# Part of q and k spread on chip, 64-row scores, attention by query halves with the experts woven in, one table of PSUM banks, layer 1 weights with the mean taken out, six fillers

### What is the reference?

```python
x = L0_attn_x                                   # (8, 512, 128) float32
xn = _layernorm(x)
s = mamba2_block_and_mlp(xn)                    # 4 heads of 64, state 64, conv 4, exact-gelu MLP 512
h = xn + attention(rms(xn)*ln1_w, wq, wk, wv, wo)    # 16 heads of 8, softmax over 512 keys
g = silu(h + moe(rms(h)*ln2_w))
x = x + s * g
xn = _layernorm(x)
q, k, v = xn@Wq + bq, xn@Wk + bk, xn@Wv + bv    # 16 heads of 8
s = (l2norm(q) . l2norm(k) / n**sigmoid(m)) @ v @ Wo + bo      # no softmax
g = silu(routed_ffn(xn))
x = x + s * g

def moe(x):                                     # 8 experts of 256, top 2 of gate logits
    for e in range(8):
        h = silu(x @ w1[e].T) * (x @ w3[e].T)
        out = out + h @ w2[e].T * we[:, None]   # every expert on every token, we = 0 where not picked

def routed_ffn(x):                              # 8 experts of 512, one per token
    aff = x @ centroids.T
    e = argmax(aff); alpha = sigmoid(aff[e])
    h = relu((layernorm(x)*ln_g[e] + ln_b[e]) @ w1[e].T + b1[e])
    return alpha * (x + h @ w2[e].T + b2[e]) + (1 - alpha) * x
```

### Which lines change?

- The rows of the first three of eight pairs of heads (`NPE = 3`) are made on the chip: selection matrices of zeros and ones (`pack_s`, a new table) multiply the parts, three matmuls each for q and k and pair, and ScalarE and VectorE copy the result into `qx` and `kx`. The other five pairs still go through DRAM.
- `kx` holds no zeros any more. A score matmul contracts over 64 rows, and the two heads of a pair are two matmuls, on rows 0 to 63 and rows 64 to 127, issued one behind the other into two banks.
- The attention is done for the first half of the queries and then for the second; the projection, the norm and the gate are done by halves too (strand t), and the first half's experts stand amid the second half's attention. The first eight half-experts take silu through tanh and one more VectorE operation.
- One table, `BANKS`, gives every use of PSUM its bank, and what each waits for.
- Layer 1's weights are multiplied by (I - 1/D) once, so that affinity and q, k, v are computed from the transposed residual itself, and the scale is applied afterwards. Layer 1's attention is a strand of its own (c), placed in the routed experts.
- Fillers: six pairs of matmuls at the front, none elsewhere.

```diff
-WEAVE = """aaaaaaaaaaaassssssaaasaasasaaaasmmsmmmammmsmmsmmmsmmsmsmsmmmamamamsmmmmmsmamamamammaamamamasmsmaamamamamamaasmam
-asmaamaamamasamamamaasmmsamamaamaaamamamamsammssaammamaasamsmamaasamaamaaasasaaaaaasaaaaaaaaaaaasaaasaaaaasaasas
-assaseaeeaaeeeeeeeeeeeeeeeeeeeeeeeeeeeleeleeeeeeleeeeleeleeeeeelfelfllfflflfflflfffffffffflffllffflfflffffflfflf
-ffffffffffffffflfffffffffffff"""
+WEAVE = """bbbbbbbbbsssssssssbsbmsmmmbssmmmsmsmsssmsmamamamaamsmmaaamamaammmsaamaaaamammsamamamaasmamaamamaamaasasmssaaaast
+asmtasaaaaasatmsasasmmeeetmseteeeeeeasaeaaaeaeeaeaasseaeetssteessestesseetteeeeeeeeeeeleeeeleeeeelelelleellllffl
+lffflflcffffcffffffffffffffffffffffffcfffffffcfffcfff"""
+
+BANKS = """0000000123456012345601243650124136540123651406234510263541603217564201365432605143620453163210643521706241350461
+2345601236045123604152306472135064210364521306542301654235740162354016230516243051624350162430516243051243065214
+3056214305621430562143056214305621430562135632405312640531264053126053124"""
...
+            def spread(p):
+                pe.wait_ge(S["sel_in"], 16 if p == 0 else 32)
+                for n in range(2):
+                    to = bank_free(("spread", p, n))
+                    for a in range(3):
+                        if p == 0 and a < 2:
+                            pe.wait_ge(S["q12"], 2 * a + n + 1)
+                        elif p == 0:
+                            pe.wait_ge(S["q3"], n + 1)
+                        ins = mmul(to[:, :], sel[:, 6 * p + 3 * n + a, :], part[:, n, a, :], start=(a == 0), stop=(a == 2))
+                    ins.then_inc(S["sp_ps"], 1)
...
+            def max_score(n):
+                G, at = divmod(n, GH)
+                H, p2 = divmod(G, NG)
+                pl, jj = divmod(at, JH)
+                p, j = 2 * p2 + pl, JH * H + jj
+                if p < NPE:
+                    pe.wait_ge(S["sp_q"], p + 1)
+                    pe.wait_ge(S["sp_k"], p + 1)
+                else:
+                    pe.wait_ge(S["qk_load"], 16 * 4)
+                to = [bank_free(("max", n, r)) for r in range(2)]
+                for r in range(2):
+                    mmul(to[r][:, :], chunk(pair_rows(qx, p, r), j), pair_rows(kx, p, r), start=True, stop=True
+                         ).then_inc(S["mx_ps"], 1)
...
+            def score(n):
+                v, pl = divmod(n, 2)
+                G, kk = divmod(v, 2)
+                H, g = divmod(G, NG)
+                p = 2 * g + pl
+                if n % 4 == 0:
+                    pe.wait_ge(S["m_load"], 32 * (G + 1))
+                to = [bank_free(("score", n, r)) for r in range(2)]
+                for k in range(2):
+                    for r in range(2):
+                        ins = mmul(to[r][:, k * TH:(k + 1) * TH], chunk(pair_rows(kx, p, r), 2 * kk + k),
+                                   pair_rows(qx, p, r)[:, TH * H:TH * (H + 1)], start=True, stop=True)
+                        if k:
+                            ins.then_inc(S["sc_ps"], 1)
...
             def up(u):
+                sa = sas[:, u % 2, :]
                 dve.wait_ge(S["sa"], u + 1)
+                if u < E:
+                    V.scalar_tensor_tensor(sa, sa, 1.0, bank(("gate", u))[:, :], ALU.add, ALU.mult
+                                           ).then_inc(S["sg"], 1)
...
+                    V.scalar_tensor_tensor(hids[:, u % 4, :], sa, 0.5, bank(("up", u))[:, :], ALU.mult, ALU.mult
+                                           ).then_inc(S["hid"], 1)
+                else:
+                    V.tensor_tensor(hids[:, u % 4, :], sa, bank(("up", u))[:, :], ALU.mult).then_inc(S["hid"], 1)
...
+                elif step == "tables":
+
+                    pe.wait_ge(S["wc"], 1)
+                    pe.wait_ge(loaded["c"], 16 * (NM + 1))
+                    to = bank_free("wc")
+                    mmul(to[:, 0:3 * D], mm[:, :], C["wqkv"], start=True, stop=True)
+                    mmul(to[:, 3 * D:3 * D + E], mm[:, :], C["centT"], start=True, stop=True).then_inc(S["wc_ps"], 1)
...
+            def affinity(h):
+                pe.wait_ge(S["x2"], h + 1)
+                turn(bank_free(("turn x2", h)), x2[:, JH * h:JH * (h + 1), :]).then_inc(S["tr_x2"], 1)
+                pe.wait_ge(S["x2T"], h + 1)
...
```

More of the change, by code:

```diff
@@ L90 @@
+2345601236045123604152306472135064210364521306542301654235740162354016230516243051624350162430516243051243065214
+3056214305621430562143056214305621430562135632405312640531264053126053124"""
+O_BANK = 7
 CP = -(-sum(PACK_C.values()) // NM)
+FRONT = 6
 def strands():
-    a = [("a", "stats")] + [("keep front", i) for i in range(6)] + [("a", "norm")]
-    a += [("keep front", i) for i in range(6, 9)] + [("a", "q, k, v")] + [("keep front", i) for i in range(9, 21)]
-    a += [("score", i) for i in range(GH)]
@@ L98, in strands @@
[L98 to L107, removed]
+    b = [("b", "stats")] + [("keep front", n) for n in range(FRONT)] + [("b", "norm"), ("b", "q, k, v")] + [("spread", p) for p in range(NPE)]
@@ L108, in strands @@
     m = []
     for g in range(NM):
-        m += [("max", n) for n in range(GM * NT * g, GM * NT * (g + 1))] + [("turn max", g)]
-    s = [("s", "dt")] + [("in", c) for c in range(3)] + [("s", "softplus"), ("s", "z")]
+        m += [("max", n) for n in range(GH * g, GH * (g + 1))] + [("turn max", g)]
+    a = []
+    for v in range(4 * NG):
+        a += [("score", 2 * v), ("score", 2 * v + 1)]
+        if v:
+            a.append(("values", v - 1))
+            if v % 4 == 0:
+                a.append(("outputs", v // 4 - 1))
+        if v % 4 == 2 and v > 4:
+            a.append(("turn out", v // 4 - 1))
@@ L112, in strands @@
+    a += [("values", 4 * NG - 1), ("outputs", NG - 1), ("turn out", NG - 1)]
+    t = [(step, h) for h in range(NH) for step in ("turn att", "att out", "norm 3", "logits", "top two")]
+    s = [("s", "dt")] + [("in", c) for c in range(3)] + [("s", "softplus")] + [("z", k) for k in range(2)]
     s += [("conv", c) for c in range(3)] + [("s", "rates"), ("s", "decays")]
@@ L117, in strands @@
     s += [("squares", NT - 1)] + [("s", step) for step in ("turn y", "mamba out", "norm 2", "bias 2")]
-    s += [("s", "tables")] + [("mlp up", c) for c in range(4)] + [("s", "mlp down")]
-    e = [("keep experts", i) for i in range(3)]
+    s += [("s", "tables")] + [("mlp up", c) for c in range(4)] + [("mlp down", h) for h in range(NH)]
+    e = []
     for u in range(NH * E):
@@ L126, in strands @@
     for h in range(NH):
[L127 to L136, removed]
-        f += {E - OV: [("spill", 0)], E - OV + 1: [("f", "diagonal"), ("spill", 1)],
[L138 to L145, removed]
+        l += [(step, h) for step in ("silu 0", "residual", "affinity", "norms", "weights", "q, k, v", "bias 2")]
+    f = [("f", "ranks"), ("sort", 0)]
+    for b_ in range(NB):
+        if b_ + 1 < EARLY:
+            f += [("sort", b_ + 1)] + (b_ == 0) * [("f", "places")]
+        elif b_ == EARLY or b_ > EARLY and b_ % NT == 0:
+            f.append(("turn xs", b_ // NT))
+        f += {E - OV: [("spill", 0)], E - OV + 1: [("f", "diagonal"), ("spill", 1)],
+              E - OV + 2: [("spill", 2)], E: [("f", "rows")]}.get(b_, [])
+        f += [("ffn up", b_)]
+        if b_ >= E:
+            f.append(("place", b_ - E))
+        if b_:
+            f.append(("ffn down", b_ - 1))
+        if b_ > E:
+            f.append(("spill back", b_ - 1 - E))
     f += [("ffn down", NB - 1), ("spill back", OV - 1)]
@@ L148, in strands @@
     f += [(step, h) for step in ("back", "output") for h in range(NH)]
-    return {"a": a, "m": m, "s": s, "e": e, "l": l, "f": f}
+    c = [("l", step) for step in ("lengths", "inverse lengths", "v.k", "v.k.o", "attention out")]
+    return {"b": b, "m": m, "a": a, "t": t, "s": s, "e": e, "l": l, "f": f, "c": c}
 def order():
@@ L157, in order, with outer, bank_uses @@
     return [every[k].pop(0) for k in weave]
-def build(nc, x, pack_f, pack_a, pack_b, pack_c, b2, out):
+def outer(v):
+    return ("O", v // 4)
+def bank_uses(step):
+    kind, n = step
+    if kind == "keep front":
+        return [(step, None, 0)]
+    if step == ("b", "norm"):
+        return [("un", "hA", 1)]
+    if step == ("b", "q, k, v"):
+        return [(("q", 0), "r1", 1), (("q", 1), "r1", 2), ("v", "vext", 1)]
+    if kind == "spread":
+        return [(("spread", n, 0), "sp_q", n + 1), (("spread", n, 1), "sp_k", n + 1)]
+    if kind == "max":
+        return [(("max", n, r), "mx", 2 * n + r + 1) for r in range(2)]
+    if kind == "turn max":
+        return [(step, "mr", n + 1)]
+    if kind == "score":
+        return [(("score", n, r), "ex", 2 * n + r + 1) for r in range(2)]
+    if kind == "values":
+        return [(outer(n), "oc", n // 4 + 1)] if n % 4 == 0 else []
+    if kind == "turn out":
+        return [(step, "att", n + 1)]
+    if kind == "turn att":
+        return [(step, "attT", n + 1)]
+    if kind == "att out":
+        return [(step, "ms3", n + 1)]
+    if kind == "norm 3":
```

(202 more changed lines are left out.)

825 lines of the change are left out of this document (374 added, 451 removed).

### What did one profiled run look like?

How to read it: one execution, slowest core, us unless ns; L and a number is a source line. 1 busy time by engine, 2 the same in 40 slices (tenths; PEclk the granted TensorE clock), 3 DMA queues, 4 the chain that set the end, 5 groups by cost and what they waited for, 6 DMA issues and landing times.

```text
span 223.9 us, 3291 instructions; the slowest of 8 cores (219.5 to 223.9 us)
## 1 busy us (share of the span) xinstructions
PE 192.9 (86%) x1118; PEld 124.2 (55%) x1129; DVE 133.4 (60%) x366; ACT 98.1 (44%) x207; POOL 69.5 (31%) x102
## 2 busy tenths in 40 slices
PE   6699308887999999998899799999999899799970
PEld 2265103333232435434348589999997478689960
DVE  3358506688888888714234465557675686747535
ACT  0359800223777454787885132222222014735441
POOL 6856760245785124431301000001100305320150
PEclk9799965699999999999999999999999999999996
DMA  6646999166240330312000000000000000410011
GB/s 121 213 111 172 168 182 419 79 157 195 56 150 27 110 112 0 115 19 93 0 4 0 0 0 3 0 0 0 3 1 1 3 0 23 125 30 27 23 47 48
DMA packets 8704, 15.88 MB, mean 71 GB/s; under 512 B 1016, under 2 KB 6960, under 8 KB 8240
## 3 DMA queue, kind: packets, MB, share of 16 engines
q1 hardware_dynamic: 8432, 15.15, 24.6%
q0 software_dynamic: 256, 0.52, 0.8%
HBM read 12.28 MB, written 3.39 MB: 70 GB/s over the span
## 4 chain that ended last, share of the span: by engine, by line
PE 63%; DVE 14%; DMA 11%; ACT 4%; issue 3%; POOL 2%; SPq 1%; POOLq 0%; DVEq 0%
PE ps L635 11%; PE ps L661 7%; PE ps L438 6%; PE ps L459 6%; PE ps L470 6%; DMA kx<-qk_scratch 5%; DVE mx L1045 5%; PE ps L517 3%; PE ps L797 3%; PE ps L782 3%; ACT pr L826 2%; PE ps L540 2%; DMA tab_f<-pack_f 2%; DMA qk_scratch<-pr 2%; PE ps L627 2%
## 5 line engine op out<-in xcount | busy, mean ns | idle before, releaser
L1045 DVE TENSOR_REDUCE mx<-ps 128x1 f32<-128x512 f32 x64 | 41.1, 682 | 11.9 <-PE ps L438 11.6
L826 ACT ACTIVATE pr<-ps 128x512 f32<-128x512 f32 x64 | 35.6, 595 | 15.8 <-PE ps L459 15.5
L438 PE MATMUL ps<-kx,qx 128*128 128x512 bf16 x61 | 24.5, 418 | 12.4 <-DMA kx<-qk_scratch 9.5
L635 PE MATMUL ps<-h,tab_b 128*128 128x256 f32 x128 | 30.4, 381 | 0.0
L635 PEld LDWEIGHTS ps<-h,tab_b 128*128 128x128 f32 x128 | 23.1, 190 | 2.5
L438 PEld LDWEIGHTS ps<-kx,qx 128*128 128x128 bf16 x64 | 6.4, 101 | 31.2 <-DVE mx L1045 16.4
L459 PE MATMUL ps<-qx,kx 128*128 128x512 bf16 x60 | 21.4, 382 | 2.5 <-ACT pr L826 1.8
L517 PE MATMUL ps<-still 128*128 128x512 bf16 x72 | 21.1, 435 | 2.0 <-DVE still L1067 1.8
L927 ACT ACTIVATE pr<-ps 128x512 f32<-128x512 f32 x16 | 9.5, 595 | 26.4 <-PE ps L635 26.4
L1212 DVE TENSOR_TENSOR pr<-pr,ps 128x512 f32<-128x512 f32 x16 | 10.9, 688 | 13.3 <-ACT pr L927 10.7
L661 PEld LDWEIGHTS ps<-tab_b,pr 128*128 128x128 f32 x128 | 16.6, 191 | 2.0 <-DVE pr L1212 0.6
(11 more groups left out here) (273 smaller groups left out, 333.5 us busy)
## 6 DMA issues: line engine op xcount, KB each, us to landing
tab_c<-pack_c SPq DMA_DIRECT2D x7, 600.5 KB
tab_b<-pack_b SPq DMA_DIRECT2D x1, 3072.0 KB, 19.3
tab_a<-pack_a SPq DMA_DIRECT2D x1, 1308.0 KB, 9.2
qk_scratch<-pr SPq DMA_DIRECT2D x3, 256.0 KB, 4.2
qx<-qk_scratch SPq DMA_DIRECT2D x2, 384.0 KB, 7.0
kx<-qk_scratch SPq DMA_DIRECT2D x2, 384.0 KB, 10.9
xs_scratch<-zeros SPq DMA_DIRECT2D x1, 704.0 KB, 6.4
tab_c<-pack_c SPq DMA_DIRECT2D x1, 600.0 KB
```

The costliest lines, as they stand in the source:

```text
L438: mmul(turn_free(("max", n))[:, :], qx[:, h // 2, j * P:(j + 1) * P], kx[:, h % 2, h // 2, :], start=True, stop=True).then_inc(S["mx_ps"], 1)
L635: ins = mmul(to[:, c * TH:(c + 1) * TH], chunk(w, 2 * e + c), h3[:, h * TH:(h + 1) * TH], start=True, stop=True)
L826: A(pr[:, GH * (u % 2) + i, :], PS[SCORE[n % 2]][:, :], ACT.Exp, scale=float(DH) ** -0.5).then_inc(S["ex"], 1)
L1045: V.tensor_reduce(mx[:, h, j:j + 1], turn_bank(("max", n))[:, :], AX.X, ALU.max).then_inc(S["mx"], 1)
```

### How fast was the old version?

| what | value |
|---|---|
| measured time, median of 3 runs | 228.94 us (226.5 to 230.33) |
| span of the profiled execution, slowest core | 223.9 us (cores: 219.5 to 223.9) |
| TensorE matmul busy | 192.9 us, 86% |
| VectorE busy | 133.4 us, 60% |
| ScalarE busy | 98.1 us, 44% |
| GpSimd busy | 69.5 us, 31% |
| mean granted TensorE clock, slowest core | 0.954 |

### What was expected?

Bounds: the front's wait for q and k through DRAM, TensorE marked busy in attention to 125 us, then experts filling TensorE to 172 us. 15 + 20 - 12 + 10 = 33 us off 228.9 us gives 196 us, 8 in 10 between 185 and 208.

### What happened to the run time?

Faster: a run takes 8.1% less time than it did.

The changed kernel takes 209.25 us (median of 5 runs, 209.11 to 209.65) against 227.95 us of the kernel before on the same chip: a ratio of 0.9191, 95% interval 0.9127 to 0.9254, 18.7 us less. The profiled execution's slowest core has a span of 207.3 us (cores: 200.9 to 207.3) against 223.9 us.

What follows compares the result with a forecast made beforehand.

Steps and rivals of the forecast that it cites:

- Step 1: Front of the kernel: with three pairs made on the chip, maxima start near 19 us instead of 33.8 us; 15 us less.
- Step 2: Attention scores: paired 64-row matmuls, if side by side, halve 46 us of TensorE score time, 20 us less; 12 us given back.
- The new waits it feared on VectorE: Attention: VectorE's 41 us of maxima plus eight operations of about 0.7 us, and the half-by-half chain; 12 us given back.
- Step 3: Fillers outside the wait and layer 1's shorter chain (no transposes of a normed tile, q, k, v early): about 10 us less.
- The way in which it could have come out slower: TensorE: half-clock stretches of 30 us without fillers, experts held behind waiting attention steps; 235 us; slower by over 2%: 0.04.

### Why was the prediction wrong?

The forecast was 196 us (185 to 208), faster; measured are 209.25 us, faster, 18.7 us less instead of the 33 us that the forecast summed up (15 + 20 - 12 + 10).

**What makes the gain.** TensorE walks its list in order. In the kernel before it was marked busy for 36.5 of the 40 us from 85 to 125 us with no expert in the list there; the change shortened the attention and put expert work into the room. The experts are the part that is shown: with just those steps moved behind the attention, everything else kept, TensorE was busy for 32.0 of the same 40 us instead of 40.0 us, the first expert matmul started at 121.0 us instead of 91.9 us, and the kernel took 221.25 us, 12.2 us more of the 18.7 us gained, though the attention itself then ended 5.3 us sooner. The shorter scores are shown as a cause, but their size only within bounds. Score matmuls of 64 rows run two at a time: two of 512 columns are over in 0.39 us, the time of one, where two successive ones of the kernel before took 0.59 us, and the two groups of scores are busy for 27.9 us in place of 45.9 us. With a separator between the two of each pair the median core took 217.3 us instead of 204.45 us, 12.9 us more; but the second of a pair then started 0.41 us after the first, twice the 0.20 us of plain succession, so about half of it, 6 us, is the likelier worth (an estimate). The Trainium skill says in "TensorE: Matmul & The Clock Gate", Part 3, Packing small matmuls, that matmuls on different row groups run concurrently; the pair's 0.39 us agrees. Whether the two causes add up, or need each other, is not shown: 12.2 and 12.9 us are together more than the whole gain, 12.2 and 6 us are not, and a kernel with both undone was not run.

**Step 1, "15 us less" because the maxima start near 19 us: this step failed.** They started at 24.9 us, 8.9 us earlier than before, since the copies of the selected rows stand behind Mamba's convolutions on VectorE and ScalarE. And an earlier first maximum is worth far less than its shift. With all eight pairs sent through DRAM the first maximum came 8.0 us later and the kernel was only 3.2 us slower (212.94 us, ratio 0.9333 against 0.9191). With the maxima moved ahead of Mamba's front they did start at 17.2 us, and the median core was 2.6 us slower. What follows the maxima sets the pace: the parts of the maxima go through DRAM, where a store of 6 KB took 5.43 us beside the 3 MB of expert weights, and Mamba's chain of small operations on GpSimd has to be through before TensorE goes on in its list. The right size of the term was about 3 us.

**Step 2, 20 us from paired scores less 12 us given back, 8 us net: the pairs do run side by side, but the step left out the largest cause.** The groups lost 18.0 us of busy time, near the 20 us, but busy time saved is not time at the end: there the pairing is worth at most 12.9 us, about 6 us by the estimate above. The forecast had put no term for the experts woven in, which are worth 12.2 us. The new waits it feared on VectorE did not come: TensorE was busy for 60.00 us of the 60 us from 85 to 145 us. What is left of the measured gain once the start's 3.2 us are taken off and the fillers' 2.8 us loss is put back is 18.7 - 3.2 + 2.8 = 18.3 us (worked out, not measured by itself); it holds the pairing, the experts and the rebuilt layer 1 together, against the 8 us of the forecast. That the total came within 1.25 us of the range is owed to this missing term, not to the terms that were there.

**Step 3, 10 us from the fillers and a shorter chain of layer 1: this step failed, in size and for the fillers in sign.** From the last expert matmul to the end it was 52.1 us before and is 51.2 us now. The first scatter of tokens comes 14.4 us behind the last expert matmul before and 13.5 us now: its chain goes back and forth between engines in short steps, VectorE's argmax, ranks and slots (5.5 us) more than TensorE's matmuls (4.5 us). Fillers stood mostly in time in which TensorE waited anyway, and kept its clock. With 19 pairs put back the changed kernel took 205.9 us (ratio 0.9067, 2.8 us faster), with its clock at 1.00 around the argmax where it had been 0.65, and 49.5 us from the last expert matmul to the end; so at a kept clock the rebuilt layer 1 may be worth some 2.6 us against the 52.1 us before (an estimate; it was not run by itself). The kernel before with only six pairs took 231.7 us (ratio 1.0152, 3.5 us slower). The section "HAM oscillation" (HAM is its name for what gates the clock) of "TensorE: Matmul & The Clock Gate" in the Trainium skill tells of idle gaps that make the engine slow again; the trace agrees: after TensorE had waited 3.8 us for a DMA, up to 43.6 us, the granted clock was 0.50 from 45 to 50 us.

**The way in which it could have come out slower,** low clocks without fillers and waits behind a fixed order, was there in kind (a mean granted clock of 0.922 on the slowest core against 0.954); the missing fillers were worth about 3 us, not the 39 us between 196 and 235 us.

Term by term: 15 us were counted for the start and it gave 3.2 us; 10 us for the fillers and layer 1, where the fillers cost 2.8 us; 8 us for what gave, with the rebuilt layer 1, 18.3 us. Together 33 us forecast, 18.7 us measured.

### What carries over to other kernels?

When an in-order engine is nearly full, look for time that can be freed in it and for independent work that can be issued into it. Here, with the woven work moved back, a third of the gain was left. When an experiment undoes something by adding an instruction, compare its rows with those of the plain case first: the separator cost TensorE, by the estimate above, about as much as the pairing that it undid. An earlier start at the head of a long interleaved stage is worth what the first step that waits on something else lets through, so follow the chain one stage further before counting it. Do not count removed fillers as saved time; ask first whether they stood in a wait, and what clock they kept.

### What did the runs show of the hardware?

Two matmuls on the two halves of the rows, 64 each, with 512 columns in bf16, were over in 0.39 us at the full clock; two successive ones on all 128 rows took 0.59 us.

A tiny transfer took longer while a big one was in flight. In the changed kernel the store of the first maxima (6 KB) takes 5.43 us and stands on the chain, as the 3 MB table is issued at 23.01 us and lands 17.2 us later; in the kernel before the same store is issued at 43.78 us, when that table has landed, and the loads behind it are issued 1.28 us later, at 45.06 us. On the eight cores of the changed kernel, all with the table in flight at the store's issue, it was 2.6 to 5.5 us from the store's issue to that of the loads; on the eight cores of the kernel before, where the table had landed on each by then, 1.3 to 1.4 us. So the earlier start ran into the table's transfer, as the changed kernel's timelines of the queue engine and of TensorE show:

```profile
34.95 0.33 SPq L474 DMA_DIRECT2D m_scratch<-mpart  x1
40.40 0.62 SPq L480 DMA_DIRECT2D qx<-m_scratch  x2
```

```profile
43.59 0.61 PE L582 MATMUL ps<-qx,kx 64*128 64x256 bf16 x4 [3.81 <-DMA qx<-m_scratch]
```

That moving the table's load would give this back wasn't tried.
